# Value products of two heads per half of the array, and whole transposes in the last two tiles

**Profiler page.** How to read it: one execution, slowest core, us unless ns; L and a number is a source line. 1 busy time by engine, 2 the same in 40 slices (tenths; PEclk the granted TensorE clock), 3 DMA queues, 4 the chain that set the end, 5 groups by cost and what they waited for, 6 DMA issues and landing times.

```text
span 510.5 us, 21148 instructions
## 1 busy us (share of the span) xinstructions
PE 501.1 (98%) x8794; PEld 429.2 (84%) x8794; DVE 299.2 (59%) x1709; ACT 254.6 (50%) x1159; POOL 88.8 (17%) x107
## 2 busy tenths in 40 slices
PE   9999999999999999999999999999999999999987
PEld 7777887788889888888889789999989988896876
DVE  3644556555766676676567666766566764724333
ACT  2333343435545554555646565555565565562721
POOL 3000000600034000610142015000330015161000
PEclk9999999999999999999999999999999999999998
DMA  8100000000000000000000000000000000000000
GB/s 336 58 3 1 3 3 2 3 1 3 3 3 3 5 6 3 3 8 3 3 3 4 8 3 3 3 3 8 4 3 3 8 4 1 8 3 1 2 8 6
DMA packets 2112, 6.86 MB, mean 13 GB/s; under 512 B 224, under 2 KB 1376, under 8 KB 1760
## 3 DMA queue, kind: packets, MB, share of 16 engines
q1 hardware_dynamic: 2016, 5.51, 2.9%
HBM read 4.99 MB, written 0.52 MB: 11 GB/s over the span
## 4 chain that ended last, share of the span: by engine, by line
PE 96%; ACT 1%; DVE 1%; issue 1%; POOL 0%; DVEq 0%
PE b L545 38%; PE bk_r L545 13%; PE bk_h L552 12%; PE bk_r L552 10%; PE bk_z L545 10%; PE b L546 4%; PE bk_h L545 4%; PE bk_r L546 2%; PE bk_h L546 1%; PE bk_z L546 1%; PE b L552 1%; DVE base L1323 0%; ACT p_e L937 0%; ACT p_t L950 0%; ACT L937 0%
## 5 line engine op out<-in xcount | busy, mean ns | idle before, releaser
L862 ACT ACTIVATE tr<-bk_r 128x4 f32<-128x4 f32 x256 | 44.4, 173 | 114.2 <-PE bk_r L546 112.2
L552 PE MATMUL bk_h<-idle 128*64 128x384 bf16 (+6 forms) x451 | 88.8, 306 | 0.0
L867 ACT ACTIVATE th<-bk_h 128x4 f32<-128x4 f32 x256 | 44.5, 174 | 83.8 <-PE bk_h L546 79.7
L1003 DVE SCALAR_TENSOR_TENSOR g_in<-tr,hist 128x4 f32<-128x4 f32 x256 | 42.8, 167 | 70.8 <-ACT tr L862 64.9
L1010 DVE SCALAR_TENSOR_TENSOR new<-tz,th 128x4 f32<-128x4 f32 x256 | 41.9, 164 | 65.2 <-ACT th L867 58.8
L552 PE MATMUL bk_r<-idle 128*64 128x384 bf16 (+5 forms) x353 | 70.9, 304 | 0.0
L546 PE MATMUL bk_z<-hist,u_half 128*64 128x4 f32 x510 | 70.2, 208 | 0.0
L545 PE MATMUL bk_z<-hist,u_half 128*64 128x4 f32 x510 | 70.0, 208 | 0.1
L545 PEld LDWEIGHTS bk_r<-new,u_half 128*64 128x64 f32 x510 | 51.4, 135 | 21.6 <-DVE new L1010 5.3
L545 PEld LDWEIGHTS bk_h<-g_in,u_half 128*64 128x64 f32 x512 | 51.0, 135 | 22.0 <-DVE g_in L1003 4.3
L546 PE MATMUL bk_r<-kept,u_half 128*64 128x4 f32 x510 | 69.2, 206 | 0.0
(11 more groups left out here) (300 smaller groups left out, 1692.0 us busy)
## 6 DMA issues: line engine op xcount, KB each, us to landing
ffn_sb<-ffn SPq DMA_DIRECT2D x1, 1986.0 KB, 13.4
mix_sb<-mix SPq DMA_DIRECT2D x1, 1416.0 KB, 8.2
x_sb<-xT SPq DMA_DIRECT2D x1, 512.0 KB, 4.7
out<-fin SPq DMA_DIRECT2D x8, 64.0 KB, 1.5
rec_sb<-rec SPq DMA_DIRECT2D x1, 448.0 KB, 3.5
first_sb<-first SPq DMA_DIRECT2D x1, 272.5 KB, 2.9
cst_sb<-cst SPq DMA_DIRECT2D x1, 234.0 KB, 5.4
```

What stands on the lines that cost most here:

```text
L552: pe.matmul(o, idle[:, 0:P // 2], idle[:, 0:n], start=start, stop=True, skip_group_check=True)
L862: act.activation(tr[:, t % 2, :], at(bk_r, t), ACT.Tanh, scale=0.5).then_inc(R["r_act"], 1)
L867: act.activation(th[:, t % 2, :], at(bk_h, t), ACT.Tanh).then_inc(R["h_act"], 1)
L1003: dve.scalar_tensor_tensor(g_in[:, t % 2, :], tr[:, t % 2, :], 1.0, h_of(t - 1), ALU.add, ALU.mult).then_inc(R["g_ready"], 1)
```

**Starting point.**

| what | value |
|---|---|
| time, median of 3 | 510.4 us (510.03 to 510.66) |
| the profiled execution | 512.33 us, span 510.5 us |
| busy: TensorE / VectorE / ScalarE / GpSimd | 501.1 / 299.2 / 254.6 / 88.8 us |
| share of TensorE in the chain that ended last | 96% |
| th of the last recurrence step begins at | 418.5 us |
| TensorE busy in 420 to 450, 450 to 480, 480 to 511 us | 29.33, 28.77, 24.53 us |
| granted TensorE clock, share of full speed, same stretches | 1.00, 1.00, 0.94 |

**Reference program.**

```python
q = _rms(heads(wq), qn_w); k = _rms(heads(wk), kn_w); v = heads(wv)
scores = jnp.einsum('bhqd,bhkd->bhqk', q, k) * HD ** (-0.5)
causal = jnp.tril(jnp.ones((T, T), bool))
scores = jnp.where(causal[None, None], scores, -jnp.inf)
attn = jax.nn.softmax(scores, axis=-1)
ao = jnp.einsum('bhqk,bhkd->bhqd', attn, v).transpose(0, 2, 1, 3).reshape(B, T, C) @ wo.T
```

**Change tried.** The cached values are laid out per batch row in 34 columns: 16 of heads 0 and 1 of the group, one of ones at `VH - 1`, 16 of heads 2 and 3, one unused. For the first key tile (c = 0) a product still writes 4 x 33 = 132 columns in each half. For later key tiles the half of the array that holds the queries of heads 0 and 1 gets 4 x 17 columns, the values of these two heads and the ones, and the other half 4 x 17, the ones and the values of heads 2 and 3: no later instruction reads what is left out. In tiles 6 and 7 the exponentials are turned by one `pe.transpose` of 128x128 in place of an `mm` with the identity. Readers on VectorE and writers on GpSimd follow the layout, and all tables of places and fillers are new (of the places only those of the values in the last three tiles are shown, and of the fillers those after the recurrence).

```diff
 EPS = 1.1920929e-07
+VH = HG // 2 * HD + 1
+VB = 2 * VH
 NEG = -1e30
...
     "pe.values": (
...
-        (488, 489, 492, 494, 494.01, 494.02, 495, 499, 500, 501, 501.01, 504, 505, 506, 506.01, 507, 508, 510,
-         510.01, 512, 516, 517, 518, 519, 520, 522, 523, 524, 525, 529, 530, 531, 532, 533, 534, 535, 545, 546,
-         547,),
-        (591, 592, 598, 602, 603, 604, 605, 606, 608, 609, 610, 611, 612, 615, 616, 617, 618, 619, 620, 623, 624,
-         625, 626, 627, 631, 632, 633, 634, 635, 636, 638, 639, 640, 641, 642, 643, 644, 647, 648, 649, 650, 651,
-         652, 653, 658, 659, 660,),
-        (672, 673, 681, 682, 683, 687, 688, 692, 693, 694, 695, 696, 697, 698, 699, 700, 701, 702, 703, 704, 708,
-         709, 710, 711, 712, 713, 715, 716, 717, 718, 719, 720, 722, 723, 724, 725, 726, 727, 729, 730, 733, 734,
-         735, 736, 737, 738, 739, 740, 746, 747, 749,),
...
+        (489, 490, 494, 494.01, 495, 495.01, 495.02, 499, 500, 500.01, 501, 504, 504.01, 505, 505.02, 505.03, 507,
+         509, 509.01, 509.02, 513, 514, 515, 516, 517, 518, 519, 520, 521, 526, 527, 528, 529, 530, 531, 532, 541,
+         542, 545,),
+        (586, 587, 592, 593, 594, 595, 597, 598, 604, 605, 606, 607, 608, 612, 613, 614, 615, 616, 617, 621, 622,
+         623, 624, 625, 628, 629, 630, 631, 632, 633, 634, 635, 637, 638, 639, 640, 641, 642, 643, 644, 645, 646,
+         647, 648, 655, 656, 657,),
+        (666, 667, 674, 675, 676, 677, 678, 679, 682, 683, 684, 685, 686, 687, 691, 692, 693, 694, 695, 696, 700,
+         701, 702, 703, 704, 705, 708, 709, 710, 711, 712, 713, 714, 715, 716, 717, 718, 719, 724, 725, 729, 730,
+         731, 732, 733, 734, 735, 736, 740, 741, 744,),
...
-FILL_AFTER = (0, 0, 0, 800, 0, 0, 0, 0, 256, 0, 0, 0, 0, 0, 0, 0, 0, 768, 0, 0, 0, 0, 0, 256, 0, 0, 0, 0, 384, 0, 0,
-              0, 0, 0, 608, 0, 0, 0, 0, 0, 0, 0, 0, 0, 0, 0, 0, 0, 0, 0, 0, 0, 0, 0, 0, 0, 0, 0, 0, 0, 0, 0, 0, 0, 0,
-              0, 0, 0, 0, 0, 0, 0, 1248, 0, 0, 0, 0, 0, 544, 0, 0, 0, 0, 0, 0, 0, 0, 0, 0, 0, 0, 0, 0, 0, 0, 0, 0, 0,
-              0, 0, 0, 0, 0, 0, 0, 0, 0, 0, 0, 0, 0, 0, 0, 0, 0, 0, 0, 0, 0, 0, 0, 0, 0, 0, 0, 0, 0, 0, 0, 0, 480, 0,
-              0, 0, 0, 0, 0, 0, 0, 0, 0, 0, 0, 0, 0, 1024, 0, 576, 2976, 0, 0, 0, 0, 0, 0, 0, 0, 0, 0, 0, 0, 0, 0, 0,
+FILL_AFTER = (0, 0, 0, 0, 0, 1792, 0, 0, 0, 0, 0, 0, 0, 0, 800, 0, 0, 0, 0, 0, 1056, 0, 0, 0, 224, 0, 0, 0, 0, 0, 0,
+              288, 0, 0, 0, 0, 0, 0, 672, 0, 0, 0, 832, 0, 0, 0, 0, 0, 0, 0, 0, 0, 0, 0, 0, 0, 0, 0, 0, 0, 0, 0, 0, 0,
+              0, 0, 0, 0, 0, 0, 0, 0, 0, 0, 0, 0, 0, 256, 0, 0, 0, 0, 0, 0, 0, 0, 0, 0, 0, 0, 0, 0, 0, 0, 0, 0, 0, 0,
+              0, 0, 0, 0, 0, 0, 0, 0, 0, 0, 0, 0, 0, 0, 0, 0, 0, 544, 0, 0, 0, 0, 0, 896, 0, 0, 0, 0, 0, 0, 0, 1120,
+              0, 0, 0, 0, 0, 0, 0, 0, 0, 0, 0, 0, 0, 0, 576, 2976, 0, 0, 0, 0, 0, 0, 0, 0, 0, 0, 0, 0, 0, 0, 0, 0, 0,
               0, 0, 0, 0, 0, 0, 0, 0, 0, 0, 0, 0, 0, 0, 0, 0, 0, 0, 0, 0, 0, 0, 0, 0, 0, 0, 0, 0, 0, 0, 0, 0, 0, 0, 0,
               0, 0, 0, 0, 0, 0, 0, 0, 0, 0, 0, 0, 0, 0, 0, 0, 0, 0, 0, 0, 0, 0, 0, 0, 0, 0, 0, 0, 0, 0, 0, 0, 0, 0, 0,
-              0, 0, 0, 0, 0, 0, 0, 0, 0, 0, 0, 0, 0, 0, 0, 0, 0, 1056,)
-FILL_LATE = 239
+              0, 0, 0, 0, 0, 0, 0, 0, 0, 0, 0, 0, 0, 0, 0, 1056,)
+FILL_LATE = 237
...
         k_c = sb("k_c", G, NC * P)
-        v_c = sb("v_c", NC, G, P + B)
+
+        v_c = sb("v_c", NC, G, B, VB)
         qkv_s = sb("qkv_s", 3 * P)
...
                         if c % 4 == 0 and (g or n):
                             pe.wait_ge(S["pt_ready"], spread(i, g, 2 * n))
-                        last = transpose(b3[:, c % 4 * P:(c % 4 + 1) * P], p_e[:, g, c * P:(c + 1) * P])
+                        turned_to, x = b3[:, c % 4 * P:(c % 4 + 1) * P], p_e[:, g, c * P:(c + 1) * P]
+
+                        last = pe.transpose(turned_to, x, ident) if i >= NC - 2 else transpose(turned_to, x)
                     last.then_inc(S["pt_ps"], 1)
...
                 def value(g, c):
@@ -741,9 +746,16 @@
                         if i == 0:
                             pe.wait_ge(ones_ready, 1)
                     pe.wait_ge(S["pt_ready"], spread(i, g, c // 2 + 1 if g < G - 1 else pairs(i)))
-                    ao = b4[:, g * (P + B):(g + 1) * (P + B)] if g < G - 1 else b3[:, 0:P + B]
-                    last = mm(ao, p_t[:, g % 2, c * P:(c + 1) * P], v_c[:, c, g, :], start=(g % 3 == 0 and c == 0),
-                              stop=(c == nk - 1))
+                    ao = (b4[:, g * B * VB:(g + 1) * B * VB] if g < G - 1 else b3[:, 0:B * VB]).rearrange(
+                        "p (b n) -> p b n", b=B)
+                    p = p_t[:, g % 2, c * P:(c + 1) * P]
+                    if c == 0:
+                        last = mm(ao[:, :, 0:VB - 1], p, v_c[:, c, g, :, 0:VB - 1], start=(g % 3 == 0))
+                    else:
+
+                        for lo, n in ((0, 0), (P // 2, VH - 1)):
+                            last = pe.matmul(ao[lo:lo + P // 2, :, n:n + VH], p[:, lo:lo + P // 2], v_c[:, c, g, :, n:n + VH],
+                                             start=False, stop=True, skip_group_check=True)
                     if c == nk - 1:
                         last.then_inc(S["pv_ps"], 1)
...
-                    ao = bk[:, 0:(hi - lo) * (P + B)].rearrange("p (g n) -> p g n", n=P + B)
+                    ao = bk[:, 0:(hi - lo) * B * VB].rearrange("p (g b n) -> p g b n", b=B, n=VB)
                     yield next(at)
                     dve.wait_ge(S["pv_ps"], nth("pv_ps", i, hi))
-                    dve.reciprocal(inv_sum[:, lo:hi, :], ao[:, :, P:]).then_inc(S["inv_ready"], 1)
+                    dve.reciprocal(inv_sum[:, lo:hi, :], ao[:, :, :, VH - 1]).then_inc(S["inv_ready"], 1)
                     if n:
...
                     for g in range(lo, hi):
                         yield next(at)
                         dve.wait_ge(S["invm_ready"], nth("invm_ready", i))
-                        o = ao_m[:, :, g, :].rearrange("p b (h d) -> p b h d", d=HD)
-                        s_ = bk[:, (g - lo) * (P + B):(g - lo) * (P + B) + P].rearrange("p (b h d) -> p b h d", h=HG, d=HD)
-                        dve.tensor_tensor(o, s_, bcast(inv_m[:, g, :, :], 3, [P, B, HG, HD]), ALU.mult).then_inc(S["aom_ready"], 1)
+                        o = ao_m[:, :, g, :].rearrange("p b (u h d) -> p b u h d", u=2, d=HD)
+                        s_ = bk[:, (g - lo) * B * VB:(g - lo + 1) * B * VB].rearrange("p (b u n) -> p b u n", u=2, n=VH)[
+                            :, :, :, 0:VH - 1].rearrange("p b u (h d) -> p b u h d", d=HD)
+                        m = inv_m[:, g, :, :].rearrange("p b (u h) -> p b u h", u=2)
+                        dve.tensor_tensor(o, s_, bcast(m, 4, [P, B, 2, HG // 2, HD]), ALU.mult).then_inc(S["aom_ready"], 1)
                 yield next(at)
...
-                    pool.tensor_scalar(v_c[:, i, :, TC * b:TC * (b + 1)], qkv_s[:, 0:P].rearrange("p (g f) -> p g f", g=G),
+                    pool.tensor_scalar(v_c[:, i, :, b, :].rearrange("p g (u f) -> p g u f", u=2)[:, :, :, 0:VH - 1],
+                                       qkv_s[:, 0:P].rearrange("p (g u f) -> p g u f", g=G, u=2),
                                        part("cst", "head_p", b, 1), 1.0, ALU.mult, ALU.mult).then_inc(S["vc_ready"], 1)
...
-            pool.memset(v_c[:, :, :, :], 0.0).then_inc(pool_setup, 1)
+            pool.memset(v_c[:, :, :, :, :], 0.0).then_inc(pool_setup, 1)
...
-            pool.tensor_copy(v_c[:, :, :, P:].rearrange("p c g b -> p (c g) b"),
+            pool.tensor_copy(v_c[:, :, :, :, VH - 1].rearrange("p c g b -> p (c g) b"),
                              bcast(part("cst", "head_p"), 1, [P, NC * G, B])).then_inc(ones_ready, 1)
...
```

More of the change, by code:

```diff
@@ L31 @@
     "act.exps": (
[8 rows of a table removed]
[8 rows of a table added]
     ),
     "act.mixture": (
[L42 to L49, removed]
+        (194, 197, 201, 205, 209, 213,),
+        (266, 269, 271, 273, 277, 281,),
+        (342, 344, 347, 348, 351, 354,),
+        (408, 410, 411, 412, 417, 420,),
+        (468, 470, 471, 472, 475, 478,),
+        (531, 532, 533, 534, 535, 536,),
+        (578, 607, 610, 611, 614, 615,),
+        (617, 618, 619, 620, 621, 622,),
     ),
     "act.part1": (
[8 rows of a table removed]
[8 rows of a table added]
     ),
     "act.qkv": (
[L62 to L69, removed]
+        (110, 122, 123, 124, 125, 126,),
+        (178, 190, 191, 192, 193, 195,),
+        (249, 261, 262, 263, 264, 265,),
+        (322, 332, 333, 333.01, 334, 335,),
+        (382, 394, 395, 395.01, 396, 397,),
+        (451, 463, 463.01, 465, 465.01, 466,),
+        (513, 523, 524, 525, 526, 527,),
+        (555, 570, 571, 572, 575, 576,),
     ),
     "act.spreads": (
[8 rows of a table removed]
[8 rows of a table added]
     ),
     "dve.attention": (
[8 rows of a table removed]
[8 rows of a table added]
     ),
     "dve.gate": (
[8 rows of a table removed]
[8 rows of a table added]
     ),
     "dve.mixture": (
```

(77 more changed lines are left out.)

**After the run.** Faster: a run takes 1.7% less time than it did.

| what | before | after |
|---|---|---|
| time, median (executions on this chip) | 510.53 us (4) | 502.0 us (4, 501.89 to 502.06) |
| the profiled execution, its span | 512.33, 510.5 us | 502.05, 500.2 us |
| th of the first and of the last recurrence step | 7.9, 418.5 us | 7.4, 417.5 us |
| from the last th to the end of the span | 92.0 us | 82.7 us |

The ratio of after to before is 0.9827, 95% interval 0.9803 to 0.985: 1.7% faster, about 8.5 us. The two profiles differ by 10.3 us. In the profiled execution of before, the granted clock fell to half (1.2 GHz) for about 3.4 us near the end. That happened in some of its executions only: of the 27 taken beside the experiments, the 13 with a mean clock of 1.0 took 509.6 to 511.0 us, and the 14 at 0.987 to 0.997 took 511.5 to 517.0 us. The profiles, and the last row of the table, therefore overstate the difference by almost 2 us.

What follows compares the result with a forecast made beforehand. The prediction took TensorE, busy 98% of the span, as the bound. Its terms, 6.4 + 2.5 + 4.5 = 13.4 us less about 1.5 us of waits, took 510.4 us to 498.5 us, range 493 to 504.5.

Steps and rivals of the forecast that it cites:

- The whole transposes: 60 products of two passes after the recurrence, 13.2 us; as single passes they save 6.6 us, counted as 4.5 us.
- The price of a pass: Distance between successive passes of one half: 0.11 us for 128 or 132 columns, 0.06 us or slightly more for 68.
- The values behind the recurrence: After the recurrence, about 64 value products shrink, two passes each, 0.05 us saved per pass: 6.4 us.
- a term of 1.5 us: About 1.5 us of the gain returns as waits on ScalarE and VectorE in the last tile.
- The values inside the recurrence: The other 48 products, inside the recurrence, are worth 4.8 us of TensorE; with the new places counted as 2.5 us.
- the steps are only partly bound by TensorE: Recurrence steps went from 1.50 to 1.67 us as attention grew, so they were taken as partly over-full.
- The two value terms: Gains from narrower value products: 6.4 us after the recurrence and 2.5 us inside it.
- with its load hidden: Condition for a whole transpose being one pass of about 0.11 us, saving 6.6 us; two passes would save nothing.
- The strongest way to a slower kernel: Whole transposes and new waits drop the last stretch's clock to 1.2 GHz, about 523 us; slower in general had 0.05.

**Why the prediction was right in direction and range, and where its terms missed.**

The main cause of the 8.5 us is the narrow value products. (A pass is one streaming of an f32 operand through the array or through one half of its columns; in halves, a product is two passes in each half.) With only these put back to 132 columns the kernel took 510.9 us, 8.9 us more than the 502.0 us of the changed kernel, and as long as the kernel before. Half of it lies inside the recurrence and half behind it, 4.3 us each. The forecast was 498.5 us with a range of 493 to 504.5; the gain came out 3.4 us short of the 11.9 forecast. The whole transposes alone came out 3.2 us short.

- **The price of a pass was read correctly.** The forecast took 0.11 us for a pass of 132 columns and the 0.06 us of a 4-column pass as the bound that a weight load sets for one of 68. Measured in bursts of four: 0.115 us and 0.06 us. That passes of 4 and of 68 columns cost the same is shown; that the load is what sets it, no run here tests.
- **The values behind the recurrence: 6.4 us forecast, 4.3 us in time.** The count was nearly right (62 products against about 64). TensorE became 5.6 us less busy there, and 1.3 us of it came back as waiting: 0.7 us on ScalarE (the turned exponentials, and the activation of the mixture), 0.4 us on VectorE (the normalised queries and keys), the rest in smaller pieces. The forecast had kept such waits apart as a term of 1.5 us for the whole change.
- **The values inside the recurrence: 2.5 us forecast for 4.8 us of passes, 4.3 us measured.** The recurrence itself became only 0.5 us shorter (410.6 to 410.1 us). But narrow values are worth 4.3 us there under the new tables, and the new tables alone cost 3.8 us (414.4 against 410.6 us, with both computations as before): they hold 8,544 more filler columns (an estimated 3.6 us, at 0.16 us for 384) and three more places of tile 5. With the old tables and both computations changed the recurrence took 409.4 us, 1.2 us less than before. The reading that the steps are only partly bound by TensorE held; the forecast missed that the tables spend the freed time. The two value terms add up to 8.9 us, just what the values cost when put back, and that is partly luck: by the profiles one was too high by 2.1 us and the other too low by 1.8.
- **The whole transposes are the mis-sized term: 4.5 us forecast, 1.3 us measured.** With these alone put back to products in halves the kernel took 503.3 us. One pass of 0.11 us each was right: 60 records for 60 transposes. The step that failed is "with its load hidden", one pass in place of two with nothing around it. Between halves and whole array there is a price at each change, twice a group, 16 groups: the first whole pass starts 0.21 us after the pass ahead of it, the second 0.16 us after the first, and the next pass in halves 0.20 us after the last, where 0.11 us is the distance without a change. With each transpose replaced by a product over the whole array, which streams the same columns in the same two passes as the products in halves, the kernel took 507.8 us, 4.5 us more than with products in halves, 0.28 us a group. A group of four transposes thus saved 0.19 us, not 0.44; and 0.8 us of the 2.1 us that TensorE gained went into waits. The Trainium skill (TensorEngine Tiling (Array Packing), Key Properties) says that "Changing tiling mode (not just tile) drains the TensorE"; this case agrees, with 0.21 us from the last pass in halves to the first whole one where two passes of one layout stand 0.11 us apart. The trace also shows that the weight load, which in halves begins 0.11 us ahead of its pass, begins only with its pass at both changes, and on the way out it is a load of 64 columns. So the width of the load doesn't explain the way out; what else lies in the price of the way in, these runs don't separate.
- **The clock.** The strongest way to a slower kernel, a fall of the granted clock in the last stretch, to about 523 us, did not come. The fall belonged to the kernel before. TensorE waited 1.94 us for `xn` of the last tile (the normalised input of its mixture), and in some executions, the profiled one among them, the granted clock then lay at half (1.2 GHz) for about 3.4 us; the 14 executions with a lowered mean clock had a median of 512.0 us, the 13 without 510.0. The new tables put eight passes of the mixture of tile 6 ahead of that wait; it shrank to 0.82 us, and all four executions of the changed kernel stood at 1.00. (In two of 29 executions of the other kernels with the new tables and the same short wait, the mean was 0.997.) With the old tables and both new computations the clock fell in all four executions and the time was 504.4 us; with filler in the wait it stayed at 1.00 and the time was 502.9 us. That is 1.5 us of the 2.4 us that the new tables give over the old ones. The Trainium skill (TensorE: Matmul & The Clock Gate, What's actually happening) says that the clock is set by how busy TensorE has been recently, and the trace agrees so far as this: the same small store ran with filler and without, and only with the idling did 1.2 GHz follow.

What stays open: neither new computation was run alone with the old tables, so the 8.9 and 1.3 us hold for the new ones. With both computations the old tables, whose recurrence is 0.7 us shorter, take 3.3 us more behind it (86.0 against 82.7 us). 1.4 us of that goes with the filled wait; they also leave three more places of tile 5 there; the rest isn't taken apart.

**What to carry to other kernels.**

Price a narrower product by the distance of successive starts and stop at the distance of the smallest product of the same weights: below that, fewer columns save nothing (here 68 columns cost the 0.06 us of 4). A product that needs the whole array between products in halves pays at both changes of layout, so what it saves has to be counted for a group of them, not for one. A freed microsecond counts only after asking whether it becomes a wait, and a wait on TensorE can cost a second time through its clock: here 1.94 us of waiting brought 1.5 us more.

**What the runs showed of the hardware that was not expected.**

- A change between halves and the whole array costs about 0.1 us on the way in (0.21 us to the next start, not 0.11), as much between the first and the second whole pass where they are products (0.05 us where they are transposes), and about 0.1 us on the way out; in all 0.32 us for a group of four products of two passes, and 4.5 us of time over 16 groups. At both changes the weight load begins with its pass and not 0.11 us ahead.
- An f32 transpose of 128x128 over the whole array is one pass, 0.11 us from start to start within a group (0.16 us from the first to the second), half of a product with the identity.
- One idle stretch of 1.94 us was followed, in 4 of 4 executions with the old tables and both new computations and in part of those of the kernel before, by a lowered mean clock; the profiles show about 3.4 us at 1.2 GHz behind it, in which passes of 128 columns started 0.22 us apart; that cost 1.5 us (504.4 against 502.9 us). With a wait of 0.81 or 0.82 us at the same point the mean clock was at least 0.999 in 31 of 33 executions of five kernels, and 0.997 in two.
